# The state scan of a two-layer decoder: its product with C on GpSimd, decay factors in PSUM, the chain's small VectorE work ahead of the scan

### Which function is being tuned?

```python
# block 1: selective scan; x is (8, 256, 256), xp (8, 256, 512)
def step(h, inp):                              # h: (batch, 512, 16)
    x_t, dt_t, B_t, C_t = inp
    A_bar = 1.0 + A[None] * dt_t[..., None]    # decay factors
    B_bar = B_t[:, None, :] * dt_t[..., None]
    h = A_bar * h + B_bar * x_t[..., None]
    y_t = jnp.sum(C_t[:, None, :] * h, axis=-1)
    return (h, y_t)
...
# block 2: one step of the chain (inp and gate depend on no state)
blended = gate * state + (1.0 - gate) * inp
state = jnp.tanh(blended @ A.T + inp @ Bm.T)
```

### What was edited?

The product with C moves from VectorE to GpSimd. It waits for the scan of its own step, for the drive of the next step and, in chunks 1 to 3, for the last small VectorE product of the chain's next step. The decay factors go to the two `gbank` PSUM banks, 64 columns for each batch; the first column of each batch has a factor of 0, and the value it starts from (`entry`) is worked out for all 64 steps at once at a chunk's head, from B's first columns, which come by a round trip through DRAM. The chain's third small product moves from behind the scan to ahead of it. A matmul that filled the gap on TensorE (`filler`) goes from chunks 1 to 3.

```diff
@@ buffers
-        abar = fsb("abar", [P, 2, B, TC + 1])
-        dbx = fsb("dbx", [P, 2, B, TC + 1])
-        scan_out = fsb("scan_out", [P, 2 * B * (TC + 1) + 2 * CC])
+        dbx = fsb("dbx", [P, 2, B, TC])
+        scan_out = fsb("scan_out", [P, 4 * CC])
...
+        entry = fsb("entry", [P, NS * ND, B])
+        b_head = fsb("b_head", [P, NS, B])
+        def abar(u):
+            return gbank[u % 2][:, :].rearrange("p (b t) -> p b t", b=B)
@@ sync, per chunk
                     sp.dma_start(dr["bcd"][s], xd[DTR:96, :]).then_inc(bc_stored, 16)
+                    heads_of_b = xd[DTR:DTR + NS, :].rearrange("n (b t) -> n b t", b=B)[:, :, 0:1].rearrange("n b o -> n (b o)")
+                    sp.dma_start(head_dram[s], heads_of_b, allow_slow_non_contiguous=True).then_inc(head_stored, 16)
                     sp.wait_ge(bc_stored, 16 * (s + 1))
+                    sp.wait_ge(head_stored, 16 * (s + 1))
+                    if s:
+                        sp.wait_ge(entry_ready, s)
+                    sp.dma_start(b_head[:, :, :].rearrange("p n b -> p (n b)"),
+                                 head_dram[s:s + 1].rearrange("o n b -> o (n b)").broadcast_to([P, NS * B])).then_inc(head_loaded, 16)
@@ scalar
-                    act.activation(abar[:, u % 2, :, 1:], btc(ee[:, u % 4, :]), ACT.Identity,
+                    act.activation(abar(u)[:, :, 1:], btc(ee[:, u % 4, :])[:, :, 1:], ACT.Identity,
                                    scale=a_coef[:, bass.ds(j, 1)], bias=1.0).then_inc(abar_ready, 1)
-                    act.activation(dbx[:, u % 2, :, 0:1], hstate[:, bass.ds(j, 1), :].rearrange("p o b -> p b o"),
+                    act.activation(dbx[:, u % 2, :, 0:1], entry[:, bass.ds(j, 1), :].rearrange("p o b -> p b o"),
                                    ACT.Copy).then_inc(h_in, 1)
...
                 if s < NCH:
-                    act.wait_ge(setup_dve, 4)
-                    act.wait_ge(h_saved, 64 * s + 2)
+                    act.wait_ge(setup_dve, 3)
+                    act.wait_ge(entry_ready, s + 1)
+                    for j in range(2):
+                        act.wait_ge(g_free[j], sum(1 for key, n in use_at.items() if n % 2 == j and before_loop(key, s)))
+                        own.did(act.activation(abar(j)[:, :, 0:1], ident[:, 0:B].rearrange("p (b o) -> p b o", o=1), ACT.Copy, scale=0.0))
+                    own.wait()
                     decay_of(0, 0)
@@ vector
                 def drive(u):
-                    own.did(dve.tensor_tensor(dbx[:, u % 2, :, 1:], btc(um[:, u % 4, :]), btc(bc[:, u // 4 % 2, 0, :]), ALU.mult))
+                    dve.tensor_tensor(dbx[:, u % 2, :, 1:], btc(um[:, u % 4, :])[:, :, 1:], btc(bc[:, u // 4 % 2, 0, :])[:, :, 1:],
+                                      ALU.mult).then_inc(dbx_ready, 1)
+                def entries():
+                    dve.wait_ge(head_loaded, 16 * (s + 1))
+                    dve.wait_ge(h_saved, 64 * s + 2)
...
+                    own.did(dve.tensor_tensor(p4, at_0(um).broadcast_to(shape), b4.broadcast_to(shape), ALU.mult))
+                    own.did(dve.tensor_tensor(e4, at_0(ee).broadcast_to(shape), coef.broadcast_to(shape), ALU.mult))
+                    own.wait()
+                    link(dve.scalar_tensor_tensor(e4, e4, 1.0, h4, ALU.add, ALU.mult))
+                    own.did(dve.tensor_tensor(e4, e4, p4, ALU.add))
+                    own.wait()
+                    dve.sem_inc(entry_ready, 1)
                 def steps(i, last):
                     for u in range(8):
...
                             dve.tensor_tensor(gs2[:, 0, :], g, s_cur[:, (u + 1) % 2, :], ALU.mult).then_inc(gs_first, 1)
-                        if s == NCH:
                             second_half(tt)
...
                             dve.wait_ge(h_saved, jj + 1)
-                            own.wait()
-                            dve.tensor_tensor_scan(hh[:, u % 2].rearrange("p b t -> p (b t)"),
-                                                   abar[:, u % 2].rearrange("p b t -> p (b t)"),
+                            dve.wait_ge(hc_ready, jj + 4)
+                            dve.wait_ge(dbx_ready, jj + 1)
+                            dve.tensor_tensor_scan(hh[:, u % 2].rearrange("p b t -> p (b t)"), gbank[u % 2][:, :],
                                                    dbx[:, u % 2].rearrange("p b t -> p (b t)"), 0.0,
                                                    ALU.mult, ALU.add).then_inc(scans, 1)
-                        if 0 < s < NCH:
-                            second_half(tt)
                         if s < NCH:
...
                                 drive(u + 1)
-                            dve.wait_ge(scans, jj + 3)
-                            dve.wait_ge(hc_used, jj + 1)
-                            dve.tensor_tensor(btc(hc[:, u % 2, :]), hh[:, u % 2, :, 1:], btc(bc[:, u // 4, 1, :]),
-                                              ALU.mult).then_inc(hc_ready, 1)
                 if s < NCH:
+                    entries()
@@ gpsimd
+            for s in range(NCH):
+                def contract(j, u, last):
+                    jj = 64 * s + j
+                    pool.wait_ge(scans, jj + 3)
+                    pool.wait_ge(hc_used, jj + 1)
+                    if not last:
+                        if s:
+                            pool.wait_ge(gs_ready, 64 * (s - 1) + j + 2)
+                        pool.wait_ge(dbx_ready, jj + 2)
+                    pool.tensor_tensor(hc[:, u % 2, :], hh[:, u % 2].rearrange("p b t -> p (b t)"), bc[:, u // 4, 1, :],
+                                       ALU.mult).then_inc(hc_ready, 1)
+                with pool.Fori(0, NS // 2 - 1) as i:
+                    for u in range(8):
+                        contract(8 * i + u, u, False)
+                for u in range(8):
+                    contract(8 * (NS // 2 - 1) + u, u, u == 7)
@@ tensor, in steps()
-                            if s < NCH:
-                                filler()
                             pe.wait_ge(gs_ready, TC * (s - 1) + j + 1)
                             transition(1, (0, 1)).then_inc(chain_mm, 1)
```

More of the change, by code:

```diff
@@ L226, in build_program @@
         bc = fsb("bc", [P, 2, 2, CC])
-        abar = fsb("abar", [P, 2, B, TC + 1])
-        dbx = fsb("dbx", [P, 2, B, TC + 1])
-        scan_out = fsb("scan_out", [P, 2 * B * (TC + 1) + 2 * CC])
-        hh = scan_out[:, 0:2 * B * (TC + 1)].rearrange("p (a b t) -> p a b t", a=2, b=B)
-        hc = scan_out[:, 2 * B * (TC + 1):].rearrange("p (a c) -> p a c", a=2)
+        dbx = fsb("dbx", [P, 2, B, TC])
+        scan_out = fsb("scan_out", [P, 4 * CC])
+        hh = scan_out[:, 0:2 * CC].rearrange("p (a b t) -> p a b t", a=2, b=B)
+        hc = scan_out[:, 2 * CC:].rearrange("p (a c) -> p a c", a=2)
         lnu = scan_out[:, 0:ND * CC].rearrange("p (d c) -> p d c", d=ND)
         hstate = fsb("hstate", [P, NS * ND, B])
+        entry = fsb("entry", [P, NS * ND, B])
+        b_head = fsb("b_head", [P, NS, B])
         pf = fsb("pf", [P, TC, KD * B])
@@ L308, in build_program @@
         bc_loaded = [sem(f"bc_loaded{j}") for j in range(2)]
+        head_stored = sem("head_stored")
+        head_loaded = sem("head_loaded")
+        dbx_ready = sem("dbx_ready")
+        entry_ready = sem("entry_ready")
         e_ready = sem("e_ready")
@@ L314, in build_program @@
         scans = sem("scans")
-        scan_seen = sem("scan_seen")
         h_saved = sem("h_saved")
@@ L410, in frees @@
             ins.then_inc(g_free[use_at[key] % 2], 1)
+        head_dram = nc.dram_tensor("head_dram", [NCH, NS, B], F32, kind="Internal").ap()
+        def abar(u):
+            return gbank[u % 2][:, :].rearrange("p (b t) -> p b t", b=B)
         def btc(ap):
@@ L658, in steps @@
                             act.wait_ge(scans, 64 * s + j + 3)
-                            act.sem_inc(scan_seen, 1)
-                            act.activation(hstate[:, bass.ds(j, 1), :], hh[:, u % 2, :, TC:TC + 1].rearrange("p b o -> p o b"),
+                            act.activation(hstate[:, bass.ds(j, 1), :], hh[:, u % 2, :, TC - 1:TC].rearrange("p b o -> p o b"),
                                            ACT.Copy).then_inc(h_saved, 1)
@@ L999, in link @@
                 own.wait()
-            dve.memset(abar[:, :, :, 0:1], 0.0).then_inc(setup_dve, 1)
             dve.memset(hstate[:, :, :], 0.0).then_inc(setup_dve, 1)
@@ L1122, in drive @@
                 def drive(u):
-                    own.did(dve.tensor_tensor(dbx[:, u % 2, :, 1:], btc(um[:, u % 4, :]), btc(bc[:, u // 4 % 2, 0, :]), ALU.mult))
+                    dve.tensor_tensor(dbx[:, u % 2, :, 1:], btc(um[:, u % 4, :])[:, :, 1:], btc(bc[:, u // 4 % 2, 0, :])[:, :, 1:],
[3 more added lines that the diff above has]
+                    dve.wait_ge(h_saved, 64 * s + 2)
+                    shape = [P, NS, ND, B]
+                    at_0 = lambda ap: btc_all(ap)[:, :, :, 0:1].rearrange("p d b o -> p (o d) b").rearrange("p (o d) b -> p o d b", o=1)
```

(12 more changed lines are left out.)

### What does the profiler show before the change?

The page is one execution under the profiler, slowest core; times in us unless marked ns, Lnnn a source line. Parts: engine busy times, 40 slices in busy tenths (PEclk is TensorE's granted clock), DMA queues, the critical chain, the costliest instruction groups (busy, mean ns, idle before and its releaser), DMA issues.

```text
span 2413.0 us, 43219 instructions
## 1 busy us (share of the span) xinstructions
PE 2038.3 (84%) x13587; PEld 1398.4 (58%) x13714; DVE 1629.4 (68%) x4305; ACT 1030.9 (43%) x3213; POOL 1.2 (0%) x5
## 2 busy tenths in 40 slices
PE   6777888978888886756679999779999999799997
PEld 2113444444444443543368888657777776688886
DVE  6997899699969994457857777635555556324242
ACT  3442444344433441217756667335555555113132
POOL 0000000000000000000000000000000000000000
PEclk8678878987797987557879999899999999899998
DMA  4221111111101111004000000000000000000000
GB/s 169 61 52 36 31 48 44 37 44 43 44 19 44 44 44 49 13 24 165 0 1 1 1 0 0 1 5 5 5 6 5 5 5 1 1 5 9 4 9 9
DMA packets 29329, 65.64 MB, mean 27 GB/s; under 512 B 3036, under 2 KB 9564, under 8 KB 27816
## 3 DMA queue, kind: packets, MB, share of 16 engines
q1 hardware_dynamic: 29224, 64.41, 8.9%
HBM read 59.94 MB, written 2.36 MB: 26 GB/s over the span
## 4 chain that ended last, share of the span: by engine, by line
PE 60%; DVE 22%; issue 11%; ACT 5%; DVEq 1%; DMA 1%; SPq 0%; ACTq 0%
PE gbank L1636 22%; PE ybank L1722 10%; PE ybank L1636 8%; DVE scan_out L1162 5%; PE ybank L1972 4%; PE cbank L1701 3%; PE ybank L1885 3%; DVE scan_out L1148 2%; PE cbank L1982 2%; PE cbank L1897 2%; PE gbank L1910 2%; DVE gs L1120 1%; ACT s_cur L653 1%; DVE a_e L1377 1%; PE gbank L1911 1%
## 5 line engine op out<-in xcount | busy, mean ns | idle before, releaser
L1722 PE MATMUL ybank<-scan_out,ident 128*128 128x512 f32 x512 | 388.4, 850 | 118.4 <-DVE scan_out L1162 118.4
L1701 PEld LDWEIGHTS cbank<-gs,a_part 128*128 128x128 bf16 x5120 | 196.8, 102 | 215.6 <-issue 147.8
L1148 DVE TENSOR_TENSOR_SCAN scan_out<-abar,dbx 128x520 f32<-128x520 f32 x256 | 316.8, 1237 | 4.4 <-ACT abar L638 2.3
L1701 PE MATMUL cbank<-gs,a_part 128*128 128x8 f16 x5120 | 203.4, 168 | 41.4 <-DVE gs L1135 22.7
L1636 PE MATMUL ybank<-m_xmT,w 128*128 128x256 f32 x1024 | 231.5, 381 | 1.0 <-issue 1.0
L1722 PEld LDWEIGHTS ybank<-scan_out,ident 128*128 128x128 f32 x512 | 99.7, 243 | 211.9 <-DVE scan_out L1162 211.6
L653 ACT ACTIVATE s_cur<-cbank 128x16 f32<-128x16 f32 x256 | 46.9, 183 | 385.9 <-PE cbank L1701 385.9
L1636 PEld LDWEIGHTS ybank<-m_xmT,w 128*128 128x128 f32 x1024 | 190.7, 191 | 29.6 <-issue 1.3
L638 ACT ACTIVATE abar<-ee,a_coef 128x512 f32<-128x512 f32 x256 | 184.8, 722 | 11.4 <-issue 7.1
L1162 DVE TENSOR_TENSOR scan_out<-scan_out,bc 128x512 f32<-128x512 f32 x256 | 175.6, 686 | 0.0
L1124 DVE TENSOR_TENSOR dbx<-um,bc 128x512 f32<-128x512 f32 x256 | 174.3, 681 | 0.6 <-DVE pparts L1238 0.3
(11 more groups left out here) (266 smaller groups left out, 3740.1 us busy)
## 6 DMA issues: line engine op xcount, KB each, us to landing
bc<-bcd SPq DMA_DIRECT2D x64, 512.0 KB, 4.8
w<-in_w SPq DMA_DIRECT2D x1, 4096.0 KB
xTc<-in_xT SPq DMA_DIRECT2D x4, 512.0 KB, 4.6
ctxT<-in_ctxT SPq DMA_DIRECT2D x1, 2048.0 KB, 13.7
xtk<-in_x_tok SPq DMA_DIRECT2D x4, 512.0 KB, 9.6
x_tok<-x2c SPq DMA_DIRECT2D x32, 64.0 KB, 2.0
w_xkv<-in_w_xkv SPq DMA_DIRECT2D x1, 2048.0 KB, 12.1
w_o<-in_w_o SPq DMA_DIRECT2D x2, 1024.0 KB, 13.1
```

The costliest lines, as they stand in the source:

```text
L1148: dve.tensor_tensor_scan(hh[:, u % 2].rearrange("p b t -> p (b t)"), abar[:, u % 2].rearrange("p b t -> p (b t)"), dbx[:, u % 2].rearrange ...
L1701: ins = pe.matmul(cbank[u % 2][:, m * B:(m + 1) * B], a_parts[a][:, k, m * P:(m + 1) * P], gs2[:, g, k * B:(k + 1) * B], start=False, stop ...
L1722: pe.matmul(ybank[d][:, :], ident[:, :], hc[:, u % 2, :], start=False, stop=True, skip_group_check=True).then_inc(hc_used, 1)
```

### How fast was the old version?

| what | value |
|---|---|
| device time, median of 3 runs | 2422.09 us (2418.55 to 2425.24) |
| span of the profiled execution | 2413.0 us; only its span is given, not its own device time |
| VectorE busy | 1629.4 us (68%) |
| TensorE matmul busy | 2038.3 us (84%) |
| ScalarE busy | 1030.9 us (43%) |
| GpSimd busy | 1.2 us, 5 instructions |
| 256 scans / drives / products with C, VectorE | 316.8 / 174.3 / 175.6 us |
| 512 records of the `hc` matmul | 388.4 us, 850 ns each |
| mean granted TensorE clock | 0.882 |

### What did the forecast say?

The prediction took VectorE to set the pace before, and a cross-engine ring to bound chunks 1 to 3 after the change. Its sum was 2422 - 30 (chunk 0) + 288 (ring) + 16 (chunk heads), about 2700 us, range 2560 to 2860.

### Faster or slower?

The kernel now needs 15.6% more time.

The changed kernel takes 2797.69 us (median of 4 runs, 2795.74 to 2801.3), against 2420.32 us before (2416.81 to 2425.24): a ratio of 1.1558, 95% interval 1.1537 to 1.1578. The profiled execution took 2795.74 us, with a span of 2793.9 us, 380.9 more than the span before.

The account below looks back on a forecast made before the run.

Parts of the forecast that it names:

- the ring: Chunks 1 to 3: product, hc matmul, chain matmuls, tanh and small products run in sequence; step 4.1 us, +288 us in total.
- the clock: TensorE in chunks 1 to 3: clock 0.67 or less lengthens the 1.13 us hc matmul; 0.5 us added per step.
- the high end of the range: Whole kernel: 2860 us, if the clock is low throughout.
- GpSimd's product: Each step of chunks 1 to 3: taken as 1.0 us, between 0.68 (as fast as VectorE) and 1.36 (twice as long).
- The step of before: Chunks 1 to 3 before the change: VectorE sets the pace, product following product every 2.60 us.
- the rise: Chunks 1 to 3: each step grows by 1.5 us, to 4.1 us, in 192 steps.
- Chunk 0: Scan alone, only VectorE binds: 64 steps save about 0.5 us each, -30 us.
- The chunk heads and ends: Four chunks: four added 512-element VectorE operations each, some 3 us, and a last product; together +16 us.
- The way to the other side: Chunks 1 to 3: ring stays open, steps take VectorE's remaining 2.1 us, about 2310 us; chance of faster 0.08.

### Why was the prediction right, and where its sum fell short?

The forecast was 2700 us, between 2560 and 2860, slower with a chance of 0.90; the time is 2797.69 us, against 2420.32 before. Direction and mechanism were right, the size 98 us short.

The main cause is a ring across four engines in the steps where scan and chain run together. GpSimd's product of step j waits for the chain's last small VectorE product of step j+1; TensorE, in program order, puts the `hc` matmul that needs this product ahead of the chain's matmuls of step j+1; those feed the tanh, and the tanh the next small products. Before, VectorE's own order had the product done without waiting for the chain's next step. With the ring a step took 4.80 us in place of 2.82, which over three chunks is 374 of the 381 us of span. That it is the ring was shown by taking it apart: with the chain's matmuls moved ahead of the `hc` matmul on TensorE, and all else as changed, the kernel took 2334.31 us, 3.45% less than before the change. GpSimd's product took 1.26 us there as well, and even a step at the low clock came after 2.56 us. With only GpSimd's wait taken out the kernel took 2579.9 us, and with the product alone put back on VectorE 2475.04 us.

Point by point, the ring in us as forecast from the rows of the kernel before, and as a step of chunk 1 in the changed kernel has it (407.05 to 411.87 us):

| link | forecast | measured |
|---|---|---|
| the last small product | 0.17 | 0.17 |
| its end to GpSimd's start | not counted | 0.08 |
| GpSimd's product | 1.0 | 1.26 |
| product's end to the `hc` matmul | 0.06 | 0.05 |
| `hc` matmul to the chain's matmuls | 0.97 + 0.5 | 1.87 |
| chain's matmuls to tanh | 0.73 | 0.76 |
| tanh to the next last small product | 0.64 | 0.63 |
| sum | 4.07 | 4.82 |

- The largest mis-sized term is the clock. The forecast said TensorE would see the clock of chunk 0, 0.67, or less, and added 0.5 us; it was granted 0.50 throughout the chunks with a chain, and the link grew by 0.90. A low clock throughout was named as the high end of the range, and this is the case that came. The trace of before had the price: in the step shown below, at the low clock, the chain's matmuls start 1.87 us after the `hc` matmul (306.86 to 308.73). With four matmuls by zero in TensorE's idle time the clock was 0.96, the link 0.96 us, and the kernel took 2623.99 us: the low clock is worth 174 us, and the ring without it would still have made the kernel slower by 205. Why the clock was low stays open: it was 0.50 too with the product put back on VectorE, where TensorE's matmuls were busy 89% of the stretch from 260 to 390 us, and 0.84 with the chain's matmuls moved ahead, where no filler came back.
- GpSimd's product was put halfway between VectorE's time and twice that; 1.26 against 0.68 us is nearly twice. The time from the last small product to GpSimd's start was left out; it is 0.08 us in 147 of 189 steps of chunks 1 to 3, and up to 0.23 in the others. The Trainium skill, "GPSIMD Engine Reference", section 3.1, gives about 2.6 cycles for an element of such a product, and section 1 a clock of 1.2 GHz; an estimate from these is 1.11 us for 512 columns, nearer to the measured 1.26 than the 1.0 that was taken.
- The step of before was taken as 2.60 us from one stretch of the timeline. The mean over the three chunks is 2.82 (177.8 / 63), since in stretches of low clock TensorE holds VectorE up. The timeline of before shows one such step, with 3.61 us from scan to scan:

```profile
306.86 2.08 PE L1722 MATMUL ybank<-scan_out,ident 128*128 128x512 f32 x2 [0.56 <-DVE scan_out L1162]
306.89 1.23 DVE L1148 TENSOR_TENSOR_SCAN scan_out<-abar,dbx 128x520 f32<-128x520 f32 x1
...
308.73 0.51 PE L1701 MATMUL cbank<-gs,a_part 128*128 128x8 f16 x12
...
310.25 0.17 DVE L1134 TENSOR_TENSOR gsf<-work,s_cur 128x16 f32<-128x16 f32 x1 [0.85 <-ACT s_cur L653]
...
310.50 1.24 DVE L1148 TENSOR_TENSOR_SCAN scan_out<-abar,dbx 128x520 f32<-128x520 f32 x1
```

  With the right base the forecast would have been some 42 us lower (0.22 x 192), so two misses cancel in part, by luck: the step came out 0.73 us longer than forecast (4.80 against 4.07), the rise only 0.48 (1.98 against 1.5).
- Chunk 0, where the chain does not run and no ring can close, was to give 30 us and gave 23.5: a step fell from 2.34 to 1.97 us. The drive takes up to 0.73 us there beside GpSimd's product (0.66 without), and the scan starts 0.1 us behind its end, where VectorE's instructions overlapped before.
- The chunk heads and ends were put at +16 us; all that lies outside the scan steps came to +31. Two of the four operations at a head read strided columns and took 1.00 to 1.04 us where the other two took 0.69, and ScalarE can write the first decay factors only behind them: VectorE then waits 1.22 us ahead of the first scan and 0.42 ahead of those of chunks 1 to 3. The low clock also lasted into the dense products that follow: between the scans of chunks 1 and 2 it was 0.89 in place of 1.00, and the stretch took 69.9 us in place of 61.8.
- The way to the other side that the forecast named, about 2310 us if the ring does not close, is close to what the swap on TensorE gave: 2334.31 us.

### What carries over to other kernels?

When work moves to another engine, write down for each new wait which step it belongs to, and follow it through the program order of every engine until it comes back: a wait on the next step, together with an in-order queue, can turn work that ran side by side into one chain for each step. Price such a ring at both clock levels that the rows show, and look first for a swap in one queue: here that turned a loss of 377 us into a gain of 84.

### What did the runs show of the hardware that was not expected?

GpSimd's product holds up a VectorE instruction that has two inputs in SBUF. Where GpSimd did not wait for the chain, a 16-column VectorE product with both inputs in SBUF (402.19) took 0.67 us in place of 0.17 to 0.18 and ended 0.03 us after GpSimd's product (401.56). In the changed kernel the drive, also with two SBUF inputs, took 0.86 us where it started 0.32 us before GpSimd's product ended (519.35), and 0.66 where it started 0.11 before (408.45, the product ending at 408.56), as it did with no product beside it. The first two lines are from the kernel without the wait, the others from the changed kernel:

```profile
401.56 1.27 POOL L1669 TENSOR_TENSOR scan_out<-scan_out,bc 128x512 f32<-128x512 f32 x1 [2.38 <-DVE dbx L1143]
402.19 0.67 DVE L1174 TENSOR_TENSOR gsf<-work,s_cur 128x16 f32<-128x16 f32 x1 [0.80 <-ACT s_cur L670]
518.41 1.26 POOL L1671 TENSOR_TENSOR scan_out<-scan_out,bc 128x512 f32<-128x512 f32 x1 [3.60 <-DVE gs L1139]
519.35 0.86 DVE L1143 TENSOR_TENSOR dbx<-um,bc 128x504 f32<-128x504 f32 x1
```

The scan, which reads its factors from PSUM, took 1.22 us with the product beside it all along. The Trainium skill, "SBUF — State Buffer", section "Who interferes with whom", says that a VectorE instruction with two SBUF inputs and a GpSimd instruction that reads SBUF contend, that this is an exclusive lock which the order of issue decides, and that a VectorE instruction with at most one SBUF input, outside VectorE's two-port modes, is free of it. By these numbers the trace agrees, save that the first 0.1 us of a drive ran beside the product at no cost; no run here shows a GpSimd product held up in its turn. So GpSimd's wait for the chain's small product guards against a real clash, of 0.5 us for such a product, but costs far more where it closes the ring: without it the kernel was 218 us faster.

A higher busy share of TensorE did not go with a higher granted clock. Between 260 and 390 us the clock was 0.50 with TensorE's matmuls busy 116.0 of 130 us (the product back on VectorE), and 0.96 at 88.7 of 130 us (four 512-column bfloat16 matmuls added to each step). The kernel before, whose step had one such matmul, had 0.79 there at 108.9 us. The busy time itself is stretched at the low clock, where an `hc` matmul took 2.08 us against 1.12 at full clock, so these shares do not compare the amounts of work.
